# A fused graph attention and layer norm: product B22 fourth in the other chain's bank in all pairs but the first, and the joint attends behind the second product

### What does this kernel compute?

```python
# x: (128, 64, 1024) f32, adj: (128, 64, 64); three 1024x1024 weights
output = einsum('bni,io->bno', x, w)
q, k   = einsum('bni,io->bno', x, wq), einsum('bni,io->bno', x, wk)
alpha  = einsum('bno,bmo->bnm', q, k)
alpha  = maximum(alpha, 0) * (adj != 0)
alpha  = softmax(alpha, axis=1)
x      = layernorm(x + einsum('bnm,bmo->bno', alpha, output))
```

### What does the change do?

In all pairs but the first, product 6 runs fourth (behind product 2) with a bank of its own: the chain bank of the other parity. Before, only odd pairs did so, and even pairs ran it last, in bank 3. In an even pair that bank is 1, in which the attend C11 of the pair before has its result, so TensorE waits there until that result has been added to the rows (`added[C11]`). In even pairs from the third on, the burst of eight attends stands between products 1 and 2; before, between 2 and 3. On VectorE the second add into `u[:, 1]` comes after the product 6 in every pair, and the statistics of the even pairs are moved up around it.

```diff
--- before.py
+++ after.py
@@ -210,7 +210,7 @@
 
 
         def place_of(j, i):
-            return ((1, 2, 3, 5, 6, 7, 4) if j % 2 == 1 else (1, 2, 3, 4, 5, 6, 7))[i]
+            return ((1, 2, 3, 5, 6, 7, 4) if j > 0 else (1, 2, 3, 4, 5, 6, 7))[i]
 
 
         def rank(j, a):
@@ -576,11 +576,9 @@
                 if j < 2:
                     pe.wait_ge(c12_ready, 4 * SGS - 3 + 2 * j)
                 else:
+
                     pe.wait_ge(v_c21, j - 1)
-                    if j % 2 == 1:
-                        pe.wait_ge(added[C11], j - 1)
-                    else:
-                        pe.wait_ge(p3_added, j // 2)
+                    pe.wait_ge(p3_added, j - 1)
                 pair_product(j, 0, chain, True)
                 if j == 0:
 
@@ -590,25 +588,28 @@
                     if j >= 3 and j % 2 == 1:
                         pe.wait_ge(added[C21], j - 1)
                 pair_product(j, 1, psum[:, 2, :], True)
-                pe.wait_ge(p1s_copied, j + 1)
-                pair_product(j, 2, chain, False)
-                if j == 0:
-                    pe.wait_ge(c12_ready, 4 * SGS)
-                    score_block(B12, y2, False, True).then_inc(scored, 1)
-                elif j % 2 == 0:
+                if j >= 2 and j % 2 == 0:
                     if j == 2:
                         pe.wait_ge(scores_read, SGS)
                     for b in BLOCKS:
                         attend(j - 2, b)
                     for b in BLOCKS:
                         attend(j - 1, b)
+                pe.wait_ge(p1s_copied, j + 1)
+                pair_product(j, 2, chain, False)
+                if j == 0:
+                    pe.wait_ge(c12_ready, 4 * SGS)
+                    score_block(B12, y2, False, True).then_inc(scored, 1)
                 elif j == PAIRS - 1:
                     for b in BLOCKS:
                         attend(j - 1, b)
                     attend(j, C11)
-                if j % 2 == 1:
+                if j > 0:
                     pe.wait_ge(v_c21, j)
-                    pair_product(j, 6, psum[:, 0, :], True)
+                    if j % 2 == 0:
+
+                        pe.wait_ge(added[C11], j)
+                    pair_product(j, 6, psum[:, 1 - j % 2, :], True)
                 pe.wait_ge(u2s_copied, j + 1)
                 pair_product(j, 3, chain, False)
                 wait(pe, v_c12, j)
@@ -623,7 +624,7 @@
                     pair_product(j, 5, chain, False, (3,))
                 else:
                     pair_product(j, 5, chain, False)
-                if j % 2 == 0:
+                if j == 0:
                     pe.wait_ge(v_c22, j + 1)
                     pair_product(j, 6, psum[:, 3, :], False)
             attend(PAIRS - 1, C21)
@@ -1132,7 +1133,7 @@
                 even = j % 2 == 0
                 burst = even and j >= 2
                 two = not even and j >= 3
-                if not even:
+                if j == 1:
                     u = us[(j - 1) % 3]
                     dve.wait_ge(pair_done, 7 * j)
                     add(u[:, 1, :], psum[:, 3, :], u[:, 1, :]).then_inc(v_c12, 1)
@@ -1159,6 +1160,8 @@
                     residual_add(j - 1, C12)
                     residual_stats(j - 2, C11)
                     residual_stats(j - 2, C22)
+                    residual_stats(j - 2, C21)
+                    variance(j - 2, 0, 4 * j - 5)
                 elif two:
                     residual_stats(j - 2, C11)
                     residual_stats(j - 2, C22)
@@ -1173,11 +1176,14 @@
                         pair_lo(j + 1, OP_T2)
                 else:
                     pair_lo(j + 1, OP_T2)
-                if not even:
+                if j > 0:
 
                     dve.wait_ge(pair_done, 7 * j + place_of(j, 6))
                     dve.wait_ge(u2s_copied, j + 1)
-                    add(u[:, 1, :], psum[:, 0, :], u[:, 1, :]).then_inc(p3_added, 1)
+                    add(u[:, 1, :], psum[:, 1 - j % 2, :], u[:, 1, :]).then_inc(p3_added, 1)
+                if burst:
+                    residual_stats(j - 2, C12)
+                    variance(j - 2, 1, 4 * j - 4)
                 if two:
                     shift_rows(j - 2, 0)
                     shift_rows(j - 2, 1)
@@ -1196,14 +1202,9 @@
                     residual_stats(j, C11)
                 if j > 0:
                     second_diagonal(j)
-                if not even:
-                    dve.wait_ge(p3_added, j // 2 + 1)
+                if j > 0:
+                    dve.wait_ge(p3_added, j)
                     add(u[:, 1, :], psum[:, 3, :], u[:, 1, :]).then_inc(v_c12, 1)
-                if burst:
-                    residual_stats(j - 2, C21)
-                    variance(j - 2, 0, 4 * j - 5)
-                    residual_stats(j - 2, C12)
-                    variance(j - 2, 1, 4 * j - 4)
                 if more:
                     pair_lo(j + 1, OP_T1)
                 if j == 0:
```

### Where does the old version spend its time?

The page is one execution under the profiler, slowest core; times in us unless marked ns, Lnnn a source line. Parts: engine busy times, 40 slices in busy tenths (PEclk is TensorE's granted clock), DMA queues, the critical chain, the costliest instruction groups (busy, mean ns, idle before and its releaser), DMA issues.

```text
span 1437.3 us, 21042 instructions
## 1 busy us (share of the span) xinstructions
PE 1426.9 (99%) x8280; PEld 1151.6 (80%) x8280; DVE 898.1 (62%) x1328; ACT 548.2 (38%) x851; POOL 398.0 (28%) x296
## 2 busy tenths in 40 slices
PE   9999999999999999999999999999999999999997
PEld 7888888888888888888888777787777778777775
DVE  7986363644536364453787766666776666677665
ACT  5645131332413233241353343444434344443433
POOL 0004040220404022040454332342333234243321
PEclk9999999999999999999999999999999999999999
DMA  8100310303131030313434245553444555444443
GB/s 293 66 1 30 117 46 1 132 30 118 45 112 50 2 132 30 118 45 104 147 90 127 83 131 179 178 178 129 144 139 133 179 178 172 129 148 142 131 150 147
DMA packets 137842, 161.82 MB, mean 113 GB/s; under 512 B 83856, under 2 KB 85904, under 8 KB 137744
## 3 DMA queue, kind: packets, MB, share of 16 engines
q1 hardware_dynamic: 137744, 160.47, 33.9%
HBM read 124.78 MB, written 35.65 MB: 112 GB/s over the span
## 4 chain that ended last, share of the span: by engine, by line
PE 99%; DMA 0%; ACT 0%; issue 0%; DVE 0%; SPq 0%; DVEq 0%
PE psum L393 30%; PE psum L394 30%; PE psum L395 30%; PE psum L466 4%; PE psum L495 4%; DMA wb<-wk_t 0%; ACT rows L773 0%; SPq L254 0%; ACT rows L840 0%; DVE rows L849 0%; DVE mr L846 0%; ACT mr L635 0%; SPq L257 0%; DVE shift L1121 0%; DVE stats L1107 0%
## 5 line engine op out<-in xcount | busy, mean ns | idle before, releaser
L393 PE MATMUL psum<-mc,vop 128*128 128x512 f32 x896 | 351.0, 392 | 0.0
L393 PE MATMUL psum<-op,mc 128*128 128x512 f32 x896 | 349.5, 390 | 0.0
L394 PE MATMUL psum<-mc,vop 128*128 128x512 f32 x896 | 349.1, 390 | 0.0
L395 PE MATMUL psum<-op,mc 128*128 128x512 f32 x896 | 348.6, 389 | 0.0
L394 PE MATMUL psum<-op,mc 128*128 128x512 f32 x896 | 348.6, 389 | 0.0
L395 PE MATMUL psum<-mc,vop 128*128 128x512 f32 x896 | 348.6, 389 | 0.0
L1237 POOL TENSOR_TENSOR op_raw<-xr 128x512 f32<-128x512 f32 x64 | 98.9, 1578 | 537.4 <-PE psum L395 537.4
L393 PEld LDWEIGHTS psum<-mc,vop 128*128 128x128 f32 x896 | 168.2, 188 | 48.9 <-issue 13.8
L395 PEld LDWEIGHTS psum<-mc,vop 128*128 128x128 f32 x896 | 168.2, 188 | 35.3
L393 PEld LDWEIGHTS psum<-op,mc 128*128 128x128 f32 x896 | 168.2, 188 | 35.2
L395 PEld LDWEIGHTS psum<-op,mc 128*128 128x128 f32 x896 | 168.2, 188 | 34.9
(11 more groups left out here) (83 smaller groups left out, 1517.6 us busy)
## 6 DMA issues: line engine op xcount, KB each, us to landing
xr<-x_t SPq DMA_DIRECT2D x128, 256.0 KB, 5.5
rows<-x SPq DMA_DIRECT2D x64, 512.0 KB, 4.5
out<-rows SPq DMA_DIRECT2D x63, 512.0 KB, 4.3
xp<-x_t SPq DMA_DIRECT2D x64, 256.0 KB, 3.1
xp<-x_t SPq DMA_DIRECT2D x128, 128.0 KB, 3.6
t_raw<-x_t SPq DMA_DIRECT2D x28, 256.0 KB, 3.2
wa<-wq_t SPq DMA_DIRECT2D x16, 256.0 KB, 6.9
wb<-wk_t SPq DMA_DIRECT2D x16, 256.0 KB, 6.9
```

The lines of the kernel that those rows point to most:

```text
L393: nc.tensor.matmul(dst, left[0], right[0], start=first, stop=False, skip_group_check=chain)
L394: nc.tensor.matmul(dst, left[0], right[1], start=False, stop=False, skip_group_check=chain)
L395: return nc.tensor.matmul(dst, left[1], right[0], start=False, stop=last, skip_group_check=chain)
```

### What were the times without the change?

| what | before |
|---|---|
| time, median of 3 | 1438.68 us (1438.64 to 1438.91) |
| profiled execution | 1439.06 us, span 1437.3 us |
| TensorE (PE) busy | 1426.9 us, 99% of the span |
| VectorE (DVE) busy | 898.1 us, 62% |
| ScalarE (ACT) busy | 548.2 us, 38% |
| GpSimd (POOL) busy | 398.0 us, 28% |
| granted TensorE clock | 0.998 of full speed |
| chain that ended last | PE 99% |

### What was expected?

The prediction took TensorE, 99% busy, to bound the pair stage; moving work saves nothing, and a new wait of about 2.8 us in 15 even pairs adds 42 us. It predicted 1480.5 us, range 1474 to 1488.

### Faster or slower?

Run time went up by 3.5%.

The changed kernel takes 1490.07 us (1485.54 to 1490.40), against 1438.66 us before in the same comparison: ratio 1.035, 95% interval 1.0337 to 1.0363. That is 51.4 us slower, where 1480.5 us with a range of 1474 to 1488 was forecast.

The account below looks back on a forecast made before the run.

Parts of the forecast that it names:

- TensorE bounds the pair stage, and only a new wait can change the time: Pair stage: TensorE is 99% busy with the same matmuls, so moving the burst and product 6 saves nothing by itself.
- The whole round trip lies between product 2 and product 6: Even pairs: ScalarE's copy and high part, then VectorE's split and add of C11, all run while product 6 waits.
- About 2.8 us a stop, 15 times, 42 us: TensorE before product 6, even pairs from the third on: standstill of about 2.8 us, 15 x 2.8 = 42 us.
- the sum: Times from product 2's last matmul through copy, high part, split, add and restart: about 2.8 us per even pair.
- the restart: TensorE starting product 6 again after the add of C11: 0.1 to 0.2 us.
- The adds for the burst are over before product 2 ends: VectorE's five adds for the burst take 3.08 us, end before product 2 does, and do not lengthen the round trip.
- the one way to "not slower": Add of C11 not behind the T2 split, done within product 2: TensorE back to back, 1438.7 us; within 0.2%: chance 0.05.

### Why was the prediction right in its mechanism and too low in its size?

**Main cause.** The changed kernel takes 1490.07 us against 1438.66 us because in 15 even pairs product 6 waits for an add on VectorE (C11 of the pair before, whose result lies in the bank that product 6 takes over), and that add stands behind a low-part split which can't run until ScalarE has copied product 2 out and made a high part. With that add put ahead of the split, and nothing else altered, the changed kernel took 1438.74 us, and the kernel before 1438.82 us beside it.

**"TensorE bounds the pair stage, and only a new wait can change the time": right.** TensorE was 99% busy before. With the wait gone, the reordered kernel is as fast as the old one (ratio 0.9999, 0.9989 to 1.0008): the new place of the burst, the bank of product 6 and the moved statistics together gain or lose nothing measurable. Nor did another wait show in the changed kernel: beside the 15 stops TensorE waited 3.3 us in all, against 2.8 us before.

**"The whole round trip lies between product 2 and product 6": right.** The trace after shows it link by link: last matmul of product 2 at 1170.26, copy 1170.68, high part 1171.18, split 1171.83, add 1172.44, product 6 at 1173.22. When the burst was put back behind product 2, so that ScalarE's share ran during the burst, the stop shrank from 2.58 to 1.91 us, and the kernel took 1475.05 us; it did not go away, since the split and the add still stood in front of product 6.

**"About 2.8 us a stop, 15 times, 42 us": right for the wait.** Two pairs took 44.77 us instead of 41.94 where the clock held, which is 2.83 us and 42.5 us in all (2.58 of each 2.83 us show as idle in the profile). The 0.1 to 0.2 us that the sum put down for the restart, without a row, came out as 0.09 us from the end of the add to product 6, and 0.31 instead of 0.227 us to the matmul after it. Added to 1438.7 us, 42 us give 1480.7, where 1480.5 was written. With 12 unused matmuls (2.72 us) in the place of the stop the kernel took 1481.60 us, 42.8 us above the kernel before.

**The step that failed: the sum had a stop cost only its own length.** "TensorE stands still for about 2.8 us ... 15 x 2.8 = 42 us" left out what TensorE does behind a stop. In this stage the kernel before had only one stop with no work on TensorE, 0.73 us near the end at 1428.70; its granted clock was 0.998 over the span, and every matmul that the forecast priced ran at the higher of the two levels, 2.4 GHz. After the change the clock fell to 1.2 GHz (granted clock 0.50, matmuls 0.43 us apart instead of 0.227) behind 5 of the 15 stops in the profiled execution, for some 3 us each; such a fall made two pairs 46.42 us long instead of 44.77. Together about 8 us: the term that was missing. With TensorE kept at work through the gap, the same chain gave 1481.60 us and a clock of 0.999, so 8.5 us of the 51 hang on the standstill and not on the length of the chain. This also put the time just above the forecast range, 1490.07 against 1488; one of the four executions, at 1485.54 us, lay inside it. The Trainium skill ("TensorE: Matmul & The Clock Gate", Part 1: The HAM clock gate) gives the gate that follows TensorE's activity two states, 1.2 and 2.4 GHz, and says that "activity releases the throttle". The stretches at 0.50 and 1.00, and the run with the gap filled (0.999), agree.

**"The adds for the burst are over before product 2 ends": right.** The five adds ran from 1165.78 for 3.07 us, and product 2's last matmul started at 1170.26. VectorE was then idle for 2.98 us with the decisive add next but one in its queue. So the one way to "not slower" that the prediction named, an add of C11 that does not stand behind the split, was not the case in this kernel; the run with that order gave the 1438.7 us that it had put there.

**What the prediction didn't look at:** the burst had covered a second hand-over in the kernel before, the copy of the chain between products 2 and 3. Moving the burst alone cost 0.69 us of waiting in each even pair, and the kernel took 1453.20 us. In the full change product 6 takes over that cover: with the add ahead of the split it follows product 2 without a stop.

### What carries over to other kernels?

When a consumer gets a new wait, look at what stands ahead of the producing instruction in its engine's fixed order, and what that in turn waits for: here a swap of two neighbouring instructions on an engine that is 60% busy was worth 51 us. Work between two dependent products is cover for a copy or a split even where nobody wrote it down as such; before moving it, list every hand-over that ran beneath it. And price a stop of TensorE at more than its length where the engine was hardly ever idle before: here 42.5 us of stops brought another 8 us at half the clock.

### What did the runs show of the hardware?

- A fall of the clock does not follow every stop of the same length: 2.58 us brought it behind 5 of 15, 1.91 us behind 4 of 15, and the stops of 0.69 us behind none of 15 (clock 0.999). With the gap filled by matmuls it came behind none of 15. Which stop brings it, these runs don't tell.
- The fall can come late or at once. Behind the stop that ended at 853.58 the matmuls first ran at full pace (0.23 us apart) and then, from 855.22, at half (0.43 us). Behind the one that ended at 1080.71 the granted clock was 0.50 from the first matmul on.
- It was not the same in each execution of the changed kernel: three took 1489.79 to 1490.40 us with a mean clock of 0.992 to 0.993, and one 1485.54 us with 0.995. With the gap filled, four executions lay within 1481.17 to 1482.81 us.
